# A depthwise convolution's weights: one transfer instead of two, earlier edge weights, patches on two queues

### What does this kernel compute?

```python
def _L1_conv_ref(x, w_large, w_small, g_l, b_l, m_l, v_l, ...):
    out = _bn(_dwconv(x, w_large, kl // 2), g_l, b_l, m_l, v_l) + _bn(_dwconv(x, w_small, ks // 2), g_s, b_s, m_s, v_s) \
        + _bn(x, g_i, b_i, m_i, v_i)
    return out
...
x = x + _L0_conv_ref(_gn(x), ...)
x = x + _L1_conv_ref(_gn(x), ...)
```

### What does the change do?

The Toeplitz table becomes two, one for each half of the partitions, so that a channel's weights for all 128 partitions are one transfer of 2 KB per partition (256 KB). The zero rows of the lower half, which stayed in the buffers, are now in the table and are read each time. The band is stored to both tables by one broadcast transfer, and the centre row is written to both, from SyncE's and ScalarE's queue. The patches of the upper half of the partitions are loaded from ScalarE's queue, issued after the result of channel 5 of a group. The late weights get buffers for 16 channels and are requested 12 channels ahead of their use in place of 4.

```diff
-TOP = HALF_ROWS - 1
-JR = TOP + KL + TOP
+TOP = (TH - 1, HALF_ROWS - 1)
+JR = TOP[0] + KL
...
-                    act.dma_start(toep_dram[b * P:(b + 1) * P, bass.ds(ix, 1), TOP * RUN:(TOP + KL) * RUN]
-                                  .rearrange("p a n -> p (a n)"),
-                                  band[:, b].rearrange("p j x u a -> p (j x u a)")).then_inc(band_out[b], 16)
+                    v = toep_dram[b * P:(b + 1) * P, 0, bass.ds(ix, 1), TOP[0] * RUN:JR * RUN].rearrange("p a n -> p (a n)")
+                    act.dma_start(bass.AP(v.tensor, v.offset, [[2 * TW * JR * RUN, P], [TW * JR * RUN - (TOP[0] - TOP[1]) * RUN, 2],
+                                                               [1, KL * RUN]]),
+                                  band[:, b].rearrange("p j x u a -> p (j x u a)").unsqueeze(1)
+                                  .broadcast_to([P, 2, KL * RUN])).then_inc(band_out[b], 16)
...
+        def send(eng, h):
+            for b in range(CB):
+                eng.dma_start(toep_dram[b * P:(b + 1) * P, h, :, (TOP[h] + mid) * RUN:(TOP[h] + mid + 1) * RUN],
+                              row[:, b].rearrange("p i x u a -> p i (x u a)")).then_inc(sent, 16)
...
-    def load_group(sp, g, par):
+    def load_half(eng, g, par, h):
...
-        G.memset(toep[0:HP, :, 0:SKIP * RUN], 0.0).then_inc(masked, 1)
...
-        late = sb("late", [P, NTOEP, ERUN], F16)
+        late = sb("late", [P, GRP, ERUN], F16)
...
+            LATE_AT = {NTOEP + 3: (1, 0), NTOEP + 7: (1, 1), 3: (0, 2), 7: (0, 3)}
+
             def load_taps(g, c):
...
-                v = toep_dram[bass.ds(ch, 1), :, :].rearrange("a i n -> (a i) n")
-                for h, skip in ((0, SKIP * RUN), (1, 0)):
-                    sp.dma_start(toep[h * HP:(h + 1) * HP, c % NTOEP, skip:KRUN],
-                                 bass.AP(v.tensor, v.offset, [[JR * RUN, TW], [RUN, HALF_ROWS], [1, KRUN - skip]])).then_inc(
-                                     toep_in[c % NTOEP], 16)
+                v = toep_dram[bass.ds(ch, 1)].rearrange("a h i n -> (a h i) n")
+                sp.dma_start(toep[:, c % NTOEP, :],
+                             bass.AP(v.tensor, v.offset, [[JR * RUN, 2 * TW], [RUN, HALF_ROWS], [1, KRUN]])).then_inc(
+                                 toep_in[c % NTOEP], 16)
...
                     if c == GRP // 2 and (inner or g + 2 < NG):
                         address(sp, (g + 2) * (TI * GRP * TJ))
                         sp.wait_ge(edge_done, g * NPC + NPC)
-                        start.load_group(sp, g + 2, par)
+                        start.load_half(sp, g + 2, par, 0)
                     if inner or g < NG:
                         load_taps(g, c)
-                        if at(g, 0) and c < NQUAD:
+                        if at(g, 0) and c < NPC:
                             load_late(0, c)
-                        if c % CPP == CPP - 1 and not (at(g, 0) and c < NTOEP):
-                            load_late(g, c // CPP)
+                        if c in LATE_AT:
+                            ahead, q = LATE_AT[c]
+                            if (inner or g + ahead < NG) and not (at(g, 0) and ahead == 0):
+                                load_late(g + ahead, q)
...
+                    if c == GRP // 2 - 3 and (inner or g + 2 < NG):
+                        address(act, (g + 2) * (TI * GRP * TJ))
+                        act.wait_ge(edge_done, g * NPC + NPC)
+                        start.load_half(act, g + 2, par, 1)
```

More of the change, by code:

```diff
@@ L70 @@
 KRUN = NS * TH * RUN
-TOP = HALF_ROWS - 1
-JR = TOP + KL + TOP
-SKIP = TH - HALF_ROWS
-LOWROWS = NS * TH - SKIP
+TOP = (TH - 1, HALF_ROWS - 1)
+JR = TOP[0] + KL
 ETAPS = KL - (TH + 1)
@@ L375, in stage_qkv @@
         band = sb("band", [P, CB, KL, TW, NU, 2], F16)
-        blank = sb("blank", [P, TOP * RUN], F16)
+        blank = sb("blank", [P, TOP[0] * RUN], F16)
         late = sb("late", [P, CB, NU, EROWS, TW, 2], F16)
@@ L452, in _ @@
             for b in range(CB):
-                for lo in (0, TOP + KL):
-                    sp.dma_start(toep_dram[b * P:(b + 1) * P, :, lo * RUN:(lo + TOP) * RUN],
-                                 blank[:, :].unsqueeze(1).broadcast_to([P, TW, TOP * RUN])).then_inc(blank_out, 16)
+                for h, lo, n in ((0, 0, TOP[0]), (1, 0, TOP[1]), (1, TOP[1] + KL, JR - TOP[1] - KL)):
+                    sp.dma_start(toep_dram[b * P:(b + 1) * P, h, :, lo * RUN:(lo + n) * RUN],
+                                 blank[:, 0:n * RUN].unsqueeze(1).broadcast_to([P, TW, n * RUN])).then_inc(blank_out, 16)
             def step(t, par, inner=False):
@@ L497, in _ @@
                 sp.wait_ge(v_out[i], 16 * UNITS)
-            sp.wait_ge(blank_out, 16 * 2 * CB)
+            sp.wait_ge(blank_out, 16 * 3 * CB)
         @block.scalar
@@ L1235, in _ @@
             sp.wait_ge(made, len(jobs))
-            for b in range(CB):
-                sp.dma_start(toep_dram[b * P:(b + 1) * P, :, (TOP + mid) * RUN:(TOP + mid + 1) * RUN],
-                             row[:, b].rearrange("p i x u a -> p i (x u a)")).then_inc(sent, 16)
+            send(sp, 0)
             sp.wait_ge(cst_ready, 1)
@@ L1241, in _ @@
                          allow_slow_non_contiguous=True).then_inc(cst_out, 16)
-            sp.wait_ge(sent, 16 * CB)
+            sp.wait_ge(sent, 16 * 2 * CB)
             sp.wait_ge(cst_out, 16)
@@ L1247, in _ @@
             make(act, 1, lambda o, i: nc.scalar.activation(o, i, ACT.Copy))
+            act.wait_ge(made, len(jobs))
+            send(act, 1)
         @block.gpsimd
@@ L1296, in depthwise_start, with first_load @@
     PITCH = NG * TI * GRP * TJ
-    def load_group(sp, g, par):
-        for h in range(2):
[L1301 to L1306, removed]
+    def load_half(eng, g, par, h):
+        v = patch_dram[h * HALF_ROWS:h * HALF_ROWS + 1, bass.ds(g, 1), :, :].rearrange("p a i n -> p (a i n)")
+        eng.dma_start(raw[h * HP:(h + 1) * HP, par].rearrange("p i c j -> p (i c j)"),
+                      bass.AP(v.tensor, v.offset, [[TH * PITCH, TW], [PITCH, HALF_ROWS], [1, TI * GRP * TJ]])).then_inc(raw_in[par], 16)
+    def first_load(sp):
+        for h in range(2):
+            load_half(sp, 0, 0, h)
     def masks(gp):
@@ L1328, in depthwise_start @@
     start.raw_in, start.masked, start.NTOEP = raw_in, masked, NTOEP
-    start.load_group, start.first_load, start.masks = load_group, first_load, masks
+    start.load_half, start.first_load, start.masks = load_half, first_load, masks
     return start
@@ L1337, in stage_depthwise @@
     CPP = GRP // NPC
-    NQUAD = NTOEP // CPP
     NCB = 4
@@ L1368, in stage_depthwise @@
         toep_in = [sem(f"toep_in{i}") for i in range(NTOEP)]
-        late_in = [sem(f"late_in{i}") for i in range(NQUAD)]
+        late_in = [sem(f"late_in{i}") for i in range(NPC)]
         side_ready = sem("side_ready")
@@ L1419, in load_late @@
                 address(sp, first * (P * ERUN), 2)
-                sp.dma_start(late[:, q % NQUAD * CPP:(q % NQUAD + 1) * CPP, :],
-                             edge_dram[bass.ds(first, CPP)].rearrange("c u x y n -> (u x y) c n")).then_inc(
-                                 late_in[q % NQUAD], 16)
+                sp.dma_start(late[:, part_of(q), :],
+                             edge_dram[bass.ds(first, CPP)].rearrange("c u x y n -> (u x y) c n")).then_inc(late_in[q], 16)
             def step(g, par, inner=False):
@@ L1426, in step @@
                     if at(g, 0) and c == 2:
-                        start.load_group(sp, 1, 1)
+                        start.load_half(sp, 1, 1, 0)
                     if c == GRP // 2 and (inner or g + 2 < NG):
@@ L1467, in last_high @@
                 ins.then_inc(hi_last_done, 1)
+            start.load_half(act, 1, 1, 1)
             for q in range(NPC - 1):
@@ L1503, in _ @@
             PARTS = CPP + 1
-            dve.wait_ge(masked, 7)
+            dve.wait_ge(masked, 6)
             V.tensor_reduce(side[:, 0:1], colsel[:, :], AX.X, ALU.add).then_inc(side_ready, 1)
@@ L1613, in channel @@
                 taps = toep[:, c % NTOEP, :].rearrange("p (s m v) -> p s v m", s=NS, m=P)
-                few = late[:, c % NTOEP, :].rearrange("p (m v) -> p v m", v=2)
+                few = late[:, c, :].rearrange("p (m v) -> p v m", v=2)
                 whole = bank[:, 0:NPIX].rearrange("p (j i) -> p j i", j=OJ)
@@ L1636, in step @@
                                 pe.wait_ge(ready, g * NPC + q + 1)
-                            pe.wait_ge(late_in[q % NQUAD], g * (16 * NPC // NQUAD) + 16 * (q // NQUAD + 1))
-                        pe.wait_ge(toep_in[c % NTOEP], g * (32 * GRP // NTOEP) + 32 * (c // NTOEP + 1))
+                            pe.wait_ge(late_in[q], g * 16 + 16)
+                        pe.wait_ge(toep_in[c % NTOEP], g * (16 * GRP // NTOEP) + 16 * (c // NTOEP + 1))
                         if inner or g >= 1 or c >= NCB:
@@ L1655, in mk_conv_kernel @@
     patch_dram = nc.dram_tensor("patch_scratch", [P, NG, TI, GRP * TJ], F32).ap()
```

(2 more changed lines are left out.)

### What did one profiled run look like?

One profiled execution on the slowest core, in us unless ns is written; L12 is line 12 of the kernel. 1 busy time (PEld: TensorE's weight loads), 2 busy tenths in 40 slices (PEclk: granted clock), 3 DMA queues, 4 the chain that ended last, 5 costly groups with the idle time before them and its releaser, 6 DMA issues. The chain is left out here.

```text
span 3101.5 us, 51004 instructions
## 1 busy us (share of the span) xinstructions
PE 2722.0 (88%) x17273; PEld 1829.4 (59%) x17273; DVE 2523.7 (81%) x3512; ACT 1482.6 (48%) x1921; POOL 77.2 (2%) x144
## 2 busy tenths in 40 slices
PE   0069999999999999999959999749989998989998
PEld 0036666666666666666645666536666676666766
DVE  7959999999999999999978999766566666667664
ACT  0044445445455555543326777635444554445543
POOL 0010000000000000000000000000000000000000
PEclk9999999999999999999979999869999999999999
DMA  9951122232222222210039999888788888888885
GB/s 339 416 176 42 57 66 73 74 91 65 76 89 70 79 81 80 85 55 11 6 117 339 348 345 350 266 173 208 193 206 220 221 203 214 209 218 223 207 212 164
DMA packets 336728, 517.09 MB, mean 167 GB/s; under 512 B 149440, under 2 KB 266944, under 8 KB 333504
## 3 DMA queue, kind: packets, MB, share of 16 engines
q1 hardware_dynamic: 319296, 448.26, 49.1%
q10 hardware_dynamic: 17280, 66.85, 7.5%
HBM read 351.88 MB, written 163.14 MB: 166 GB/s over the span
## 5 line engine op out<-in xcount | busy, mean ns | idle before, releaser
L782 PE MATMUL qk_qb<-qk_xhi,whi 128*128 128x384 f16 x2592 | 846.3, 327 | 19.5 <-DVE qk_xlo L678 14.3
L782 PE MATMUL qk_qb<-qk_xlo,whi 128*128 128x384 f16 x2592 | 846.2, 326 | 0.0
L782 PE MATMUL qk_qb<-qk_xhi,wlo 128*128 128x384 f16 x2592 | 846.2, 326 | 0.0
L699 DVE SCALAR_TENSOR_TENSOR qk_dw<-qk_pool,qk_wd,qk_dw 128x768 f32<-128x768 f32 (+2 forms) x864 | 837.0, 1009 | 0.1
L1619 PE MATMUL cv_cb<-cv_hi,cv_toep 128*128 128x288 f16 x1536 | 364.3, 297 | 117.7 <-DMA cv_late<-toeplitz_edge_scratch 87.9
L686 DVE TENSOR_REDUCE qk_pool<-qk_qb 128x192 f32<-128x768 f32 x432 | 411.9, 954 | 67.1 <-PE qk_qb L782 50.1
L1486 ACT ACTIVATE cv_res<-cv_cb,cv_cst 128x288 f32<-128x288 f32 x384 | 190.1, 501 | 517.7 <-PE cv_cb L1625 468.8
L1536 DVE TENSOR_TENSOR cv_lo<-cv_norm,cv_hi 128x1300 f16<-128x1300 f32 x96 | 145.5, 1515 | 291.2 <-ACT cv_hi L1458 291.2
L1625 PE MATMUL cv_cb<-cv_hi_next,cv_toep 128*128 128x288 f16 x1536 | 367.5, 300 | 0.0
L782 PEld LDWEIGHTS qk_qb<-qk_xhi,whi 128*128 128x128 f16 x2592 | 254.0, 98 | 182.7 <-DVE qk_xlo L678 16.1
L782 PEld LDWEIGHTS qk_qb<-qk_xhi,wlo 128*128 128x128 f16 x2592 | 253.9, 98 | 168.3 <-issue 1.0
(11 more groups left out here) (164 smaller groups left out, 3495.4 us busy)
## 6 DMA issues: line engine op xcount, KB each, us to landing
patch_scratch<-pr_turned SPq DMA_DIRECT2D x75, 832.0 KB, 9.4
cv_raw<-patch_scratch SPq DMA_DIRECT2D x48, 1300.0 KB, 12.1
st_x<-in_x SPq DMA_DIRECT2D x24, 2304.0 KB, 17.1
qk_xf<-in_x SPq DMA_DIRECT2D x72, 768.0 KB, 4.2
pr_xb<-in_x SPq DMA_DIRECT2D x24, 2304.0 KB, 9.9
out<-cv_rows ACTq DMA_DIRECT2D x72, 768.0 KB, 5.5
cv_toep<-toeplitz_scratch SPq DMA_DIRECT2D x384, 128.0 KB, 5.6
cv_toep<-toeplitz_scratch SPq DMA_DIRECT2D x384, 96.0 KB, 4.2
```

The costliest lines, as they stand in the source:

```text
L699: V.scalar_tensor_tensor(acc, pool[:, o, r + y:r + y + n, x:x + PW], wd[:, o, k:k + 1], acc, ALU.mult, ALU.add).then_inc(taps_done, 1)
L782: ins = nc.tensor.matmul(qbank[s % NQB][:, h, 0:2 * W], w[:, b, o * P:(o + 1) * P], x[:, par, j // 2, b, at_row:at_row + 2 * W], start=n = ...
```

### What were the times without the change?

| | before |
|---|---|
| time, median of 3 runs | 3112.62 us (3100.88 to 3113.49) |
| the profiled execution | 3103.42 us, span 3101.5 us |
| TensorE matmul busy | 2722.0 us, 88% of the span |
| VectorE busy / ScalarE busy | 2523.7 us, 81% / 1482.6 us, 48% |
| a channel's weights, per issue | 128 KB (5.6 us to land) and 96 KB (4.2 us), 384 of each |
| late weights, per issue | 128 KB, 96 issues, 3.0 us to land |
| patches, per issue | 1300 KB, 48 issues, 12.1 us to land |
| output stores, per issue | 768 KB, 72 issues, 5.5 us to land |

### What did the forecast say?

TensorE was taken to bound the kernel from about 2000 us on, stalling only for late weights. Saving 122 us, less 20 for new waits and 4 for centre rows, gave about 98 us: 3015 us, range 2975 to 3070, 8 in 10.

### What happened to the run time?

Change in run time: -4.2%.

The changed kernel takes 2976.29 us (median of 4 runs, 2972.88 to 2976.55) against 3106.75 us before; the ratio is 0.9577, 95% interval 0.9549 to 0.9605, about 130 us less. The profiled execution has a span of 2974.7 us against 3101.5.

The account below looks back on a forecast made before the run.

Parts of the forecast that it names:

- which wait goes: TensorE's waits for the few weights of the last rows, 22 times, 87.9 us in all, were to go.
- The second term: Slow matmuls in the channel behind each stall, 4.08 us against 2.52 for the next; 1.56 us each, 34 us over 22 stalls.
- the reason given for the second: Half of the patches leave SyncE's in-order queue for ScalarE's, so less stands ahead of the late weights, which landed after 13.71 us.
- SyncE's issuing is off the path: One weight transfer instead of two saves issue time on SyncE, but that time was taken not to bound the kernel.
- bytes would give 20 us back: 32 KB more weights per channel, 9512 KB per group, bring transfers near the bound; some 20 us of new waits.
- The doubled centre rows: Between the stages, the centre row written to both tables costs a few us, 4 in the sum.
- 122 - 20 - 4: Waits and slow matmuls saved (122 us), less new waits (20) and doubled centre rows (4): about 98 us gained.
- The route to the other side: DMA engines already set the pace at 203 KB/us: 46.8 us per group, kernel at 3175 us; slower by over 0.5% 0.10.

### Why was the prediction right, and where it was not?

**The main cause.** Before, 2600 KB of patches were requested in one go once per group of 16 channels, and small weights requested right behind them landed too late: TensorE waited 22 times, 87.9 us, and ran slow matmuls behind each wait. The change requests the second half of the patches five channels after the first. That alone, with a single queue and the old lead, takes the kernel from 3100.25 to 2982.33 us (0.9620), and the longest landing time of the small weights from 14.1 to 9.0 us. The whole change takes 2976.29 us. The longer lead alone also removes most of the wait, so the two overlap in the change; the lead with the single weight transfer, but without the patches' move, was not run.

**Right: which wait goes, and that a stall costs more than itself.** The forecast took the waits on these late weights, 87.9 us, as the gain, and added 1.56 us of slow matmuls per stall, 34 us in all, read from one stall. All the waits went. The second term was undersized: in the stage TensorE is busy for 941.1 us before and 893.7 after, with the same 6588 matmuls, so 47 us came back beside the waits, about 2.2 us per stall. Six matmuls right behind a stall took 1.62 us, and those of the next channel 0.73; the granted clock from 2200 to 2900 us rose from 0.94 to 1.00. The Trainium skill, page "TensorE: Matmul & The Clock Gate", part 1, says that the array runs at half its clock after it has been idle; by that page, a stall is followed by matmuls at half pace, and the trace agrees.

**Half right: what removes the wait.** The forecast named two means, the lead of 12 channels and that half of the patches leaves the queue. Either suffices for most of it: the lead alone gave 2993.82 us, with 16.0 us of short waits for channel weights left, the patches' move alone 2984.93. But they do not add, and the reason given for the second was wrong. It is not the other queue that helps. With both halves in one queue but five channels apart the kernel took 2982.33 us; with both halves in the other queue at once, 3238.36 us. The Trainium skill, page "DMA: Bandwidth & Descriptors", section "Rules for kernel authors", says that spreading transfers over issuing engines does not help bandwidth, since they all run on the same 16 DMA engines and interleave; these two runs agree. Beside the other two parts the lead adds nothing that the times can tell: without it the changed kernel took 2977.80 us.

**Wrong, at little cost: that SyncE's issuing is off the path.** In the chain before, SyncE issues loads for 10.8 us between the release of a buffer and the request of the late weights. With the single weight transfer alone, half as many weight issues, that stretch is 0.9 us, and yet 80.0 of the 87.9 us of waits remain.

**Wrong: that bytes would give 20 us back.** The forecast set the 256 KB/us that 9512 KB per group would need beside the 201 to 226 GB/s that the engines moved before at seven to eight tenths busy, and took off some 20 us for new waits. There were none: TensorE was busy 700 of 700 us from 2200 to 2900 us. At the old busy share per byte the DMA engines would have needed 0.84 x 260/213, more than 1.02 of their time; they showed 0.91. With the one weight transfer alone the busy share fell from 0.84 to 0.81 while the rate rose from 213 to 226 GB/s, 9% less engine time per byte. So this part, which the forecast counted only as bytes added, lowers the load on the engines by more than its bytes raise it: 1.06 x 0.91 = 0.96. It gives nothing while the burst stalls TensorE (3110.86 us alone, 0.3% above before), and some 7 us afterwards (2984.93 to 2977.80 us); whether the cheaper bytes or SyncE's halved issues give these 7 us was not separated. The Trainium skill, page "DMA: Bandwidth & Descriptors", section "Rules for kernel authors", also advises one transfer over 128 partitions in place of two over halves; the direction agrees. Whether the larger runs (2 KB for 1.5) or the fewer transfers make the bytes cheaper was not taken apart.

**Nearly right: the start.** The doubled centre rows were put at 4 us. From the second normalisation to the first matmul of the stage it became 5.6 us longer (36.11 to 41.72). With the single weight transfer and its two tables alone it is 4.2 us longer (40.35), and with the patches' move alone 2.8 us (38.92), a term that the forecast lacked. That one comes from the second group's patches, requested from ScalarE's queue as the stage starts, beside the first group's weights: with both their halves left in SyncE's queue the stretch is 36.15 us, with one half moved 38.92, with both 43.39.

The sum of the forecast, 122 - 20 - 4 = 98 us, stands against 135.3 - 8.5 = 126.8 us in the spans. The term of 20 us is the larger miss, the 13 us of slow matmuls the other. The time, 2976.29 us, lies 1.3 us above the low end of the range, 2975: the main mechanism held, but that the range held the time is partly luck. The route to the other side, DMA engines that already set the pace at 203 KB/us, did not exist: after the change a group of 9512 KB takes 894.7/24 = 37.3 us, 255 KB/us.

### What carries over to other kernels?

When TensorE waits once per period for a small transfer, look at what large transfer was requested just ahead of it: cut that one and request its parts some work apart, before adding buffers or queues. Another queue did not protect the small transfers from the burst here; it made the victim one with less time until its use, and the wait grew from 4.0 to about 9.6 us once a group. Don't price added bytes at the DMA share per byte of the old transfers when the change also alters their shape: read the share and the rate of a stretch in a run with the new shape, and divide.

### What was not expected of the hardware?

- Replacing two transfers over 64 partitions (96 and 128 KB) by one over 128 (256 KB) lowered the DMA engines' share from 0.84 to 0.81 while they moved 226 in place of 213 GB/s.
- A transfer of 128 KB that was alone with weights in its queue took 16.22 us to land while 2600 KB were requested from the other queue; behind the same burst in one queue it had taken 13.71 us.
- A stall of 4.0 us on average cost TensorE about 2.2 us more in slow matmuls, another half of the wait itself.
